# Mixture-of-experts weight loads: each in two transfers, three under way, landings counted on one semaphore

**Trace summary.** The page is one execution under the profiler, slowest core; times in us unless marked ns, Lnnn a source line. Parts: engine busy times, 40 slices in busy tenths (PEclk is TensorE's granted clock), DMA queues, the critical chain, the costliest instruction groups (busy, mean ns, idle before and its releaser), DMA issues. The chain is left out here.

```text
span 281.2 us, 7096 instructions; the slowest of 8 cores (279.3 to 281.2 us)
## 1 busy us (share of the span) xinstructions
PE 251.9 (90%) x2695; PEld 191.4 (68%) x2695; DVE 133.9 (48%) x345; ACT 102.2 (36%) x224; POOL 52.1 (19%) x95
## 2 busy tenths in 40 slices
PE   7998999999989889899899899989769997889963
PEld 3587976977757668555797599987528665636762
DVE  6438425677686676205574357867301221112123
ACT  2303057751566533852444666562101220110200
POOL 7101101000015951000060000216302330200000
PEclk9999999999999999999999999999997999979998
DMA  5494003000000000000099999969999999999502
GB/s 111 84 175 124 3 7 79 2 0 2 1 3 0 3 0 2 0 2 0 10 339 305 328 295 296 286 181 331 317 307 316 331 310 305 302 313 329 206 2 72
DMA packets 14226, 42.75 MB, mean 152 GB/s; under 512 B 1301, under 2 KB 5930, under 8 KB 14194
## 3 DMA queue, kind: packets, MB, share of 16 engines
q1 hardware_dynamic: 13564, 41.90, 48.6%
q10 hardware_dynamic: 630, 0.40, 0.6%
HBM read 41.80 MB, written 0.50 MB: 150 GB/s over the span
## 5 line engine op out<-in xcount | busy, mean ns | idle before, releaser
L1102 DVE TENSOR_REDUCE at_mx<-at_vbank 128x1 f32<-128x326 f32 (+2 forms) x44 | 22.4, 556 | 8.5 <-PE at_vbank L724 8.4
L1576 PE MATMUL di_vbank<-ys,e2s 128*128 128x193 f32 (+1 forms) x96 | 19.4, 342 | 2.7 <-DVE ys L1853 2.7
L1849 DVE COPY all_lg<-di_sbank 128x384 f32<-128x384 f32 x16 | 8.9, 557 | 26.5 <-PE di_sbank L1541 26.5
L1853 DVE COPY_PREDICATED ys<-all_second,di_sbank 128x192 f32<-128x192 int32 x16 | 5.1, 372 | 33.4 <-ACT ys L1715 33.4
L1715 ACT COPY ys<-di_sbank 128x192 f32<-128x192 f32 x16 | 4.3, 323 | 44.4 <-PE di_sbank L1560 44.4
L1576 PEld LDWEIGHTS di_vbank<-ys,e2s 128*128 128x128 f32 (+1 forms) x96 | 15.7, 188 | 3.7 <-issue 3.2
L1560 PE MATMUL di_sbank<-wt_w,all_lg 64*32 64x192 f32 x480 | 14.2, 325 | 3.0 <-issue 2.2
L958 ACT CAST at_qT<-at_sbank 128x384 fp32r<-128x384 f32 x24 | 10.5, 492 | 17.1 <-PE at_sbank L687 17.1
L1707 ACT ACTIVATE hid<-di_mbank 128x384 f32<-128x384 f32 x8 | 3.9, 491 | 26.9 <-PE di_sbank L1510 26.9
L1560 PEld LDWEIGHTS di_sbank<-wt_w,all_lg 64*32 64x32 f32 x480 | 10.4, 105 | 4.6 <-issue 3.9
L1541 PEld LDWEIGHTS di_sbank<-all_ident,hid 128*128 128x128 f32 x48 | 8.0, 229 | 8.0 <-issue 7.9
(11 more groups left out here) (299 smaller groups left out, 630.8 us busy)
## 6 DMA issues: line engine op xcount, KB each, us to landing
wt_w<-in_L_ffn_w_dram SPq DMA_DIRECT2D x18, 1152.0 KB, 7.5
late<-in_L_ffn_w_dram SPq DMA_DIRECT2D x6, 1152.0 KB, 7.3
after_phi<-in_L_ffn_w_dram SPq DMA_DIRECT2D x4, 1152.0 KB, 7.4
all_lg<-in_L_ffn_w_dram SPq DMA_DIRECT2D x2, 1152.0 KB, 8.2
w1last<-in_L_ffn_w_dram SPq DMA_DIRECT2D x2, 1152.0 KB, 7.4
pt_img<-in_x_dram SPq DMA_DIRECT2D x6, 196.0 KB, 6.4
phi_in<-in_L_ffn_phi_dram SPq DMA_DIRECT2D x1, 768.0 KB, 7.7
pt_pw_a<-in_L_tok_proj_w_dram SPq DMA_DIRECT2D x1, 216.0 KB, 3.1
```

The lines of the kernel that those rows point to most:

```text
L1102: dve.tensor_reduce(mx[u][:, t, h0:h0 + 2 * n - 1:2], o[:, 0:n * keys].rearrange("p (n k) -> p n k", n=n), AX.X, ALU.max).then_inc(v_freed, 1)
L1576: mm = pe.matmul(cbank[t][0:r, b * (D + 1):(b + 1) * (D + 1)], e2s[b][:, i, t * P:t * P + r], ys[:, b, i % YS, :], start=(i == 0 and b == ...
L1849: dve.tensor_copy(hT[:, DT * half:DT * half + DT, :], tbank[:, 0:HID].rearrange("p (t c) -> p t c", t=DT)).then_inc(t_read, 1)
```

**Timings so far.**

| | before |
|---|---|
| median of 2 timed runs | 287.18 us (285.46 to 288.89) |
| profiled execution: its own time, its span | 282.72 us, 281.2 us |
| spans of the 8 cores | 279.3 to 281.2 us |
| granted TensorE clock, by core | 0.984 to 0.994 |
| busy: TensorE, VectorE, ScalarE, GpSimd | 90%, 48%, 36%, 19% |
| weight loads | 32 of 1152 KB, the first issued at 139.03 us |
| matmuls of `down`, last step | begin at 270.45 us |

**Task.**

```python
def _L0_ffn_ref(x, phi, ln_g, ln_b, w1, b1, w2, b2):   # x: 16 x 325 x 192; w1: 64 x 192 x 384; w2: 64 x 384 x 192
    phi_n = phi * jax.lax.rsqrt(jnp.sum(jnp.square(phi), axis=0, keepdims=True) + EPS_NORM)
    logits = jnp.einsum('bmd,npd->bmnp', x, phi_n)
    D = jax.nn.softmax(logits, axis=1)
    C = jax.nn.softmax(logits.reshape(bsz, m, n * p), axis=-1)
    Xs = jnp.einsum('bmd,bmnp->bnpd', x, D)
    hdn = _layernorm(Xs, ln_g[:, None, :], ln_b[:, None, :])
    hdn = jnp.einsum('bnpd,ndh->bnph', hdn, w1) + b1[:, None, :]
    hdn = jax.nn.gelu(hdn, approximate=False)
    Ys = jnp.einsum('bnph,nhd->bnpd', hdn, w2) + b2[:, None, :]
    Ys = Ys.reshape(bsz, n * p, d)
    return jnp.einsum('bsd,bms->bmd', Ys, C)
```

**Change tried.** Each load becomes two transfers of 576 KB, one for each index of the tile's middle axis, and three transfers may be under way in place of two loads. A transfer adds 16 to one of four semaphores, taken in turn. When SyncE has waited for the second transfer of a load, just before it issues the transfer three behind it, it adds 1 to `landed`. TensorE waits on `landed` alone, for the count that the place of its load in the fixed order `LOADS` gives. After its loop SyncE waits for the last three transfers and then issues stores.

```diff
-                for j in halves_in(i):
-                    pe.wait_ge(weights.w1_in[j % RING1], 16 * (j // RING1 + 1))
+                pe.wait_ge(weights.landed, in_order(1, halves_in(i)))
...
-                for j in halves_in(i):
-                    pe.wait_ge(weights.w2_in[j % RING2], 16 * (j // RING2 + 1))
+                pe.wait_ge(weights.landed, in_order(2, halves_in(i)))
...
+            last_landed(sp, weights)
             for t in range(QT):
                 store(sp, stored, 0, t)
...
-        self.landings = []
-        self.w1_in = [a.sem(f"w1_in{j}") for j in range(RING1)]
-        self.w2_in = [a.sem(f"w2_in{j}") for j in range(RING2)]
+        self.started = 0
+        self.part_in = [a.sem(f"part_in{q}") for q in range(2 * PARTS)]
+        self.landed = a.sem("landed")
...
-UNDER_WAY = 2
...
-    if len(w.landings) >= UNDER_WAY:
-        eng.wait_ge(*w.landings[-UNDER_WAY])
-    w.landings.append((landed, value))
+PARTS, UNDER_WAY = 2, 3
+LOADS = [(k, j) for j in range(EARLY + 1) for k in (1, 2)] \
+    + [(k, j) for j in range(EARLY + 1, EARLY + 3) for k in (1, 2)] \
+    + [(1, j) for j in (8, 9, 7, 10, 11)] + [(2, 7), (2, 8), (1, 12), (1, 13), (2, 9), (2, 10), (1, 14), (1, 15)] \
+    + [(2, j) for j in range(11, HALVES)]
+
+
+def in_order(k, js):
+
+    return max(LOADS.index((k, j)) for j in js if j < HALVES) + 1
+
+
+def load(eng, w, k, j):
+
+    assert LOADS[w.started // PARTS] == (k, j)
+    dst, src = (w.w1s[j % RING1], w.w1[j]) if k == 1 else (w.w2s[j % RING2], w.w2[j])
+    for q in range(PARTS):
+        behind_landed(eng, w)
+        eng.dma_start(dst[:, q, :], src[:, q, :]).then_inc(w.part_in[w.started % (2 * PARTS)], 16)
+        w.started += 1
+
+
+def behind_landed(eng, w):
+
+    n = w.started - UNDER_WAY
+    if n >= 0:
+        eng.wait_ge(w.part_in[n % (2 * PARTS)], 16 * (n // (2 * PARTS) + 1))
+        if n % PARTS == PARTS - 1:
+            eng.sem_inc(w.landed, 1)
+
+
+def last_landed(eng, w):
+
+    for _ in range(UNDER_WAY):
+        behind_landed(eng, w)
+        w.started += 1
...
 def load_w1(eng, w, j):
 
-    behind_landed(eng, w, w.w1_in[j % RING1], 16 * (j // RING1 + 1))
-    eng.dma_start(w.w1s[j % RING1], w.w1[j]).then_inc(w.w1_in[j % RING1], 16)
+    load(eng, w, 1, j)
...
 def load_w2(eng, w, j):
 
-    behind_landed(eng, w, w.w2_in[j % RING2], 16 * (j // RING2 + 1))
-    eng.dma_start(w.w2s[j % RING2], w.w2[j]).then_inc(w.w2_in[j % RING2], 16)
+    load(eng, w, 2, j)
```

More of the change, by code:

```diff
@@ L1971, in select_group @@
                            ident2[:, n:n + PAIR_E - 1:2].unsqueeze(2).to_broadcast([P, GE, EC]))
-UNDER_WAY = 2
-def behind_landed(eng, w, landed, value):
-    if len(w.landings) >= UNDER_WAY:
-        eng.wait_ge(*w.landings[-UNDER_WAY])
-    w.landings.append((landed, value))
+PARTS, UNDER_WAY = 2, 3
[22 more added lines that the diff above has]
+        w.started += 1
 def load_w1(eng, w, j):
-    behind_landed(eng, w, w.w1_in[j % RING1], 16 * (j // RING1 + 1))
-    eng.dma_start(w.w1s[j % RING1], w.w1[j]).then_inc(w.w1_in[j % RING1], 16)
+    load(eng, w, 1, j)
 def load_w2(eng, w, j):
-    behind_landed(eng, w, w.w2_in[j % RING2], 16 * (j // RING2 + 1))
-    eng.dma_start(w.w2s[j % RING2], w.w2[j]).then_inc(w.w2_in[j % RING2], 16)
+    load(eng, w, 2, j)
 def fusion_kernel(nc, i, out):
```

**Effect.** Run time went up by 0.9%.

The changed kernel takes 286.95 us (median of 42 runs) against 285.72 us for the kernel before (median of 41 runs). Some executions of either kernel fall into a slower state with a lower clock on one die, so every ratio here compares only executions outside it. The ratio is 1.009, 95% interval 1.007 to 1.011: slower by 0.9%, some 2.6 us. The profiled execution took 286.06 us and its span is 284.0 us (core 6); the cores' spans run from 280.4 to 284.0 us, where before they ran from 279.3 to 281.2.

The account below looks back on a forecast made before the run. The prediction took TensorE to bound the expert steps, with the weight queue full as well. From 287.2 us it took 1.2 us, 1 us for shorter gaps and 0.2 us for fewer waits, giving 286.0 us, range 281.5 to 289.5.

Parts of the forecast that it names:

- The rate should stay: Weight stream in the expert steps: three halves still leave one full load, 3.7 us of work, queued at a landing.
- The other side: Engines dry 0.25 us on each of 64 transfers, 16 us of stream, 298 us at worst; slower by over 2%: 0.05.
- No step waits for weights: Expert steps: no step of the chain waits for weights; the last load lands some 5 us before the last `down`.
- 5 us of slack: Last load there at about 266 us, last `down` at 270.45; said to cover the later count to TensorE.
- The gaps are instruction fetch behind weight transfers: Gaps of 2.48 us at 207.46 and 1.86 us at 245.29 in TensorE's chain, argued as delayed fetch, not shown.
- The gain from a shallower queue: One and a half loads queued in place of two could shorten 4.3 us of TensorE gaps by a quarter, 1 us.
- The count by SyncE: Landings counted for TensorE: delay well under 1 us while SyncE waits for transfers; fewer TensorE waits put at 0.2 us saved.

Follow-up runs that it names:

- the kernel at 0.76: The changed kernel with two half transfers under way in place of three; 320.66 us in one run, beside 283.71 us for the kernel before.

**Why the prediction missed the direction.**

The main cause of the measured 0.9% is a slower weight stream: the transfers land twice as often, and each landing leaves the DMA engines partly idle for a moment. With three half loads under way in place of two whole ones, the rate in the expert steps (190 to 260 us) fell from 313 to 297 GB/s, and the last weights landed 4.1 us later. TensorE's waits for weights rose from 1.0 to 3.4 us per core. The gaps in which it waits for nothing that the profile shows fell from 5.2 to 4.4 us. Together that is 1.6 us per core, and the clock, 0.958 against 0.965 over 70 us, adds an estimated 0.5 us. The mean span of the eight cores rose by 2.0 us, from 280.4 to 282.4, and that of the slowest core by 2.8.

How these 1.6 us split into waits and gaps differs from one profiled execution to the next. With whole loads and only the counting changed they were 1.7 and 4.0 us; with the three halves waited for directly, 2.3 and 5.7. The sum is steadier: 6.2 and 5.7 us with two whole loads, 7.8 and 8.0 with three halves, and the rates are 313 and 311 against 297 and 300 GB/s. So the loss goes with the splitting and the depth, with and without the count.

- **"The rate should stay" was the step that failed.** The prediction argued that a landing leaves one full load's worth (1152 KB) queued either way, and so lost nothing. By the packet records 890 KB were left at a landing before and 804 KB after, and the 16 engines were idle for 3.2 us of 70 before and 6.6 after. That is 0.18 and 0.19 us per landing: the cost of a landing is nearly the same, and there are 64 in place of 32. With a fourth half under way 1229 KB were left and 0.04 us lost; with only two halves 471 KB and 0.61 us. The loss sits around the landing: before, the idle share of the engines was 0.01 to 0.02 in the first 0.7 us after one and 0.10 to 0.11 from 2.0 to 2.3 us after it. The rates give nearly the same as an estimate: against the 322 GB/s of the four halves, a whole load lost 0.10 us (3.77 for 3.66 us), a half 0.15 (1.99 for 1.83) and a half with only two under way 0.68. Which part of it is completion and which the start of the new transfer stays open. The Trainium skill, "DMA: Bandwidth & Descriptors", section "Anatomy of one DMA — SWDGE (gpsimd) path", gives a fixed 2.0 us per transfer on GpSimd's path, most of it completion. On SyncE's path a transfer of 72 KB, with up to two more under way, took 2.7 us to land here, which is of that order.
- **The other side was named and priced too high.** Engines dry by 0.25 us on each of 64 transfers were put at 16 us of stream and 298 us. Measured are 0.19 us on 64, less the 0.18 us on 32 that were there before, an estimated 6.4 us of stream; the last load landed 4.1 us later, and 2.4 us reached TensorE as waits. It was held unlikely because of the step above.
- **"No step waits for weights" was read from one core.** The prediction counted on 5 us of slack, and that was the slack of the last `down` (the matmuls with w2) on core 1. Two steps earlier, cores 3 and 7 already waited 3.1 and 2.3 us for a w2 load before the change. The cores that waited had the shorter gaps, 3.0 us on these two against 6.1 on core 1, which waited for no weights: gaps delay a core, and a delayed core finds its weights there. So there was hardly any slack for a slower stream.
- **The gaps are instruction fetch behind weight transfers: right, and now shown.** In the kernel before, the changed one and the one with four halves, each gap of 0.7 us and more ends 0.9 to 1.6 us after a 16 KB instruction packet. With most of the weight traffic taken away the gaps fell from 4.4 to 0.9 us per core. The gain from a shallower queue was put at 1 us; the two profiles differ by 0.8 us, but two kernels with the same three halves differ among themselves by 1.3, so a gain of this size is not shown.
- **The count by SyncE costs nothing measurable: right.** With whole loads, two under way, and only the counting changed the kernel took 0.9975 (0.9942 to 1.0007) of before. With the halves and no counting it was still slower, 1.0058 (1.0017 to 1.0098). A counted wait ended about 0.1 us later after the landing than a direct one.
- **That 286.0 us lies close to the measured 286.95 is luck.** It started from 287.2 us, the median of the two runs known then; over 41 runs the kernel before takes 285.72 us. The forecast was a gain of 1.2 us, and the measured change is a loss of some 2.6 us.

The queue depth trades one wait for the other. A fourth half under way brought the rate to 322 GB/s and the weight waits to 0.3 us, but the gaps rose to 7.3 us and the clock fell to 0.948, and the time was 1.0084 (1.0047 to 1.012) of before, as slow as three halves.

**What to carry to other kernels.**

Count landings, and not only the bytes left in the queue at a landing: splitting a transfer doubles the moments at which the engines can run dry, and by the time a landing is seen part of the next transfer has already been moved. A busier DMA queue is not free where TensorE runs a long straight program, as its instruction fetches start later beside the weight traffic; look for "issue" gaps inside a run of equal matmuls, and compare gaps and weight waits together when the depth is tuned. Before calling a wait absent or a slack safe, read all cores.

**What the runs showed of the hardware that was not expected.**

- The exposed part of TensorE's instruction fetch grows with the DMA share: 1.4 us per core at 0.76, 4.4 at 0.92, 5.2 at 0.97, 7.3 at 0.99 (and 0.9 at 0.30). In two other kernels it was 4.0 (0.96) and 5.7 (0.92), so it is a trend with scatter. In the kernel at 0.76 TensorE also waited 33.8 us for weights, time in which a fetch can hide.
- Four half loads moved 322 GB/s where two whole ones of the same bytes moved 313.
- A landing cost 0.04 us of idle DMA engines with 1229 KB left under way, 0.18 to 0.20 with 798 to 901 KB, and 0.61 with 471 KB.
- TensorE's mean granted clock over the expert steps was 1.00 with 1.0 us of gaps and waits for weights, 0.965 with 6.2 us, and 0.875 with 35 us. It does not follow their sum closely: with 8.0 us it was 0.988 in one kernel, with 7.8 us 0.958 in another.
